# Moving the row-maximum transfers of a fused attention and feed-forward kernel from GpSimd's DMA queue to SyncE's

## The chip, the cores and the metric

The kernel runs on one core of one Trainium2 chip. The metric is the device time of one execution in microseconds (us); the time of a kernel is the median over its runs.

## The reference

The input is 128 sequences of 64 tokens with 128 features, and a context of the same shape. One layer of cross attention with 16 heads of width 8 is followed by a gated feed-forward step:

```python
x = x + _L0_xattn_ref(_layernorm(x), ctx, ctx, Wq, bq, Wk, bk, Wv, bv, Wo, bo)
x = x + _L0_ffn_ref(_layernorm(x), weight, bias, so_*, si_*)
# attention, per sequence and head
scores = einsum('bhqd,bhkd->bhqk', q, k) / sqrt(8)
ctx = einsum('bhqk,bhkd->bhqd', softmax(scores), v)
# feed-forward: two gates, each a softmax over 128 channels of which the 32 largest are kept
out_branch = top32(softmax(gate_out(x))) * (x @ weight)
in_branch = (top32(softmax(gate_in(x))) * x) @ weight
return out_branch + in_branch + bias
```

The gates have a batch normalisation over all tokens, so the feed-forward gates of any token need every token's attention first.

## The kernel before

The 128 sequences are cut into 16 groups of 8. In the first half of the program a loop over a step number t runs from -3 to 17 on every engine, and in step t each engine works on several groups at once: group t+3 is loaded and normalised, group t+2 gets its keys and queries, group t+1 is copied into the stacked layout, group t gets its row maxima, group t-1 its exponentials and values, group t-2 its residual and the input of the gates. The second half does the gates and the feed-forward step of the 16 groups.

**The row maximum and its way.** Queries and keys are split into three bf16 parts. `write_parts` (L228) writes the parts of a group from SBUF to a scratch tensor in HBM, two DMAs of 192 KB for keys and two for queries. `stack` (L240) reads them back, 12 DMAs of 64 to 192 KB, so that the parts lie under one another on 96 partitions of `kst` (keys) and `qst` (queries). `query_side` (L328) on TensorE forms the scores with queries as rows, VectorE takes the largest score of each row (`row_max`, L668), splits it in two bf16 numbers (`max_parts`), TensorE turns them (`turn_max`, L341), and ScalarE copies them out as the tile `mT` (`max_out`, L534). `max_rows` (L827) is a DMA of 16 KB that puts `mT` on partitions 96 to 99 of `qst`. Then `key_side` (L281) forms the scores again with keys as rows, on 100 partitions; the four added ones subtract the row maximum. ScalarE's exponentials (L501) and the products with the values (`values`, L295) follow.

**Two halves.** A group has four pairs of sequences. `max_rows(g, 0)` serves pairs 0 and 1, `max_rows(g, 1)` pairs 2 and 3. `key_side(g, 0)` waits for the first DMA, `key_side(g, 2)` for the second.

**What sets the order.** Every engine has its instructions in an order written by hand; an engine stops at a wait, and all that stands behind it stops too. In step t TensorE has in this order: `key_side(t-1, 0)`, `turn_max(t-1, 1)`, `key_side(t-1, 1)`, `out_proj(t-2, 1)`, `keys(t+2)`, `values(t-1, 0)`, `key_side(t-1, 2)`, then the `query_side` blocks of group t with the rest of group t-1 between them, `turn_max(t, 0)` after the fourth, `values_in(t)` (L363) after the fifth, and at the end `convolve` and `turn_x`. The semaphore `pe_v` counts `values_in`.

SyncE (SP) issues all other DMAs of this half. In step t: `load_x(t+5)`, `load_ctx(t+4)`, the 12 DMAs of `stack(t+1)`, `write_parts` of the keys of group t+2, `write_parts` of the queries of group t+2. `load_ctx(t+4)` waits for `pe_v` to count `values_in(t)`; it is left out once t+4 reaches 16. The DMA queue of SP and that of GpSimd (POOL) are two queues.

GpSimd has in step t: `max_rows(t-1, 1)`, the small operations of two `rstd`, `split_keys(t+2)` (L814 to L820), `add_bias(t+1)` (L806), `max_rows(t, 0)`.

Of the kernel before, what the change touches and what calls it, by code (L numbers as in the profile page):

```python
# [25 lines left out]
MROWS = 2 * ROWS  # L26
KROWS = MROWS + 4
# [13 lines left out]
def wait(eng, sem, value):  # L41

    if value > 0:
        eng.wait_ge(sem, value)


def build(nc, x, ctxT, wq, wk, wv, wo, bqk, bv, bo, bf, ffn_w, conv, gate_cols, lin_w, ident, minus_rows, out):
    with ExitStack() as ctx:
        def sb(name, shape, dt=F32):
            return ctx.enter_context(nc.sbuf_tensor(name, shape, dt))  # L50
# [4 lines left out]
        def sem(name):  # L55
            return ctx.enter_context(nc.semaphore(name))
# [6 lines left out]
        qst = [sb(f"qst{s}", [128, HEADS, HALF], BF16) for s in range(2)]  # L63
# [18 lines left out]
        mT = sb("mT", [64, 2, 128], BF16)  # L82
# [70 lines left out]
        m_moved = [[sem(f"m_moved{h}{s}") for s in range(2)] for h in range(2)]  # L153

        pe_xT, pe_q, pe_k, pe_v = sem("pe_xT"), sem("pe_q"), sem("pe_k"), sem("pe_v")
        pe_row, pe_col, pe_pv = sem("pe_row"), sem("pe_col"), sem("pe_pv")
# [4 lines left out]
        act_mT, act_exp, act_attnT = sem("act_mT"), sem("act_exp"), sem("act_attnT")  # L161
# [21 lines left out]
        def there(g):  # L183
            return 0 <= g < GROUPS

        def tile(tensor, g):
            return tensor[:, PAIRS * g:PAIRS * (g + 1), :]
# [7 lines left out]
        @block.sync  # L195
        def _(sp):
            def load_x(g):
                if g >= 4:

                    wait(sp, dve_ag1, g - 3)  # L200
                sp.dma_start(tile(xr, g), tile(x, g)).then_inc(x_in[g % 4], 16)

            def load_ctx(g):
                wait(sp, pe_v, g - CTX_RING + 1)
                sp.dma_start(cT[g % CTX_RING][:, :, :], ctxT[:, g]).then_inc(ctx_in[g % CTX_RING], 16)

            load_x(0)
            sp.dma_start(idf[:, :], ident).then_inc(id_in, 16)
            load_ctx(0)
            for dst, src in ((wk_sb, wk), (wq_sb, wq), (bqk_sb, bqk)):  # L210
                sp.dma_start(dst[:, :], src).then_inc(qk_in, 16)
            load_x(1)
            load_ctx(1)
            for dst, src in ((wv_sb, wv), (wo_sb, wo), (bv_wide, bv), (bo_row, bo), (conv_sb, conv), (gcol, gate_cols),
                             (wf_sb, ffn_w), (lin_sb, lin_w), (bf_row, bf)):
                sp.dma_start(dst[:, :], src).then_inc(rest_in, 16)
            for s in range(2):

                sp.wait_ge(gp_zero if s == 0 else dve_zero, 1)
                sp.dma_start(kst[s][MROWS:KROWS, :, :, :].rearrange("r h a t -> r (h a t)"), minus_rows).then_inc(rows_in, 16)  # L220
            load_x(2)

            def write_parts(g, parts, scratch, done, moved, ready):
                s = g % 2
                wait(sp, ready, 4 * g + 4)
                wait(sp, moved[s], STACK * (g // 2))
                for a in range(2):
                    sp.dma_start(scratch[s][a].rearrange("n c t -> c n t"),  # L228
                                 parts[:, :, a * HALF:(a + 1) * HALF]).then_inc(done[s], 16)

            def stack(g, scratch, done, moved, to_keys):
                s = g % 2
                wait(sp, done[s], WRITES * (g // 2 + 1))
                for a in range(2):
                    r = a * ROWS
                    for n in RUNS:
                        first = PARTS - n if to_keys else 0
                        src = scratch[s][a, first:first + n].rearrange("n (i h) t -> (n i) h t", h=HEADS)
                        dst = kst[s][r:r + n * DH, :, a, :] if to_keys else qst[s][r:r + n * DH, :, :]
                        sp.dma_start(dst, src).then_inc(moved[s], 16)  # L240
                        r += n * DH

            for t in range(FIRST, LAST + 1):
                if 3 <= t + 5 < GROUPS:
                    load_x(t + 5)
                if 2 <= t + 4 < GROUPS:
                    load_ctx(t + 4)
                if there(t + 1):

                    wait(sp, pe_col, 8 * t)  # L250
                    stack(t + 1, k_scratch, k_out, k_moved, True)
                    stack(t + 1, q_scratch, q_out, q_moved, False)
                if there(t + 2):
                    write_parts(t + 2, k_parts, k_scratch, k_out, k_moved, gp_split)
                if there(t + 2):
                    write_parts(t + 2, q_parts, q_scratch, q_out, q_moved, dve_split)

            for g in range(GROUPS):
                wait(sp, g2_sum, 4 * g + 4)
                sp.dma_start(tile(out, g), y_sb[g % 2][:, :, :]).then_inc(out_done[g % 2], 16)  # L260
            for s in range(2):
                sp.wait_ge(out_done[s], 16 * GROUPS // 2)
# [526 lines left out]
        def _(pool):  # L789
            def rstd(g, ag, ve, rs, nm, ready, out_sem, used):  # L790
                wait(pool, out_sem, 4 * g)
                wait(pool, ready, g + 1)
                pool.tensor_scalar(ve[:, :], ag[:, :, 1], LN_EPS, None, ALU.add).then_inc(out_sem, 1)
                wait(pool, used, g)
                wait(pool, out_sem, 4 * g + 1)
                pool.tensor_tensor(rs[:, :], ve[:, :], half_neg[:, :], ALU.pow).then_inc(out_sem, 1)
                wait(pool, out_sem, 4 * g + 2)
                pool.tensor_tensor(nm[:, :], ag[:, :, 0], rs[:, :], ALU.mult).then_inc(out_sem, 1)
                wait(pool, out_sem, 4 * g + 3)
                pool.tensor_scalar(nm[:, :], nm[:, :], -1.0, None, ALU.mult).then_inc(out_sem, 1)  # L800
# [8 lines left out]
            def split_keys(g):  # L809
                wait(pool, act_k, g + 1)  # L810
                if g >= 1:
                    wait(pool, k_out[(g - 1) % 2], WRITES * ((g - 1) // 2 + 1))
                wait(pool, gp_split, 4 * g)
                pool.tensor_copy(k_parts[:, 2, :], k32[:, :]).then_inc(gp_split, 1)  # L814
                wait(pool, gp_split, 4 * g + 1)
                pool.tensor_tensor(k_rest[:, :], k32[:, :], k_parts[:, 2, :], ALU.subtract).then_inc(gp_split, 1)
                wait(pool, gp_split, 4 * g + 2)
                pool.tensor_copy(k_parts[:, 1, :], k_rest[:, :]).then_inc(gp_split, 1)
                wait(pool, gp_split, 4 * g + 3)
                pool.tensor_tensor(k_parts[:, 0, :], k_rest[:, :], k_parts[:, 1, :], ALU.subtract).then_inc(gp_split, 1)  # L820

            def max_rows(g, hp):
                s = g % 2
                wait(pool, act_mT, 2 * g + hp + 1)

                wait(pool, pe_col, 8 * (g - 1))
                pool.dma_start(qst[s][MROWS:KROWS, :, hp * 128:(hp + 1) * 128], mT[:, hp, :]).then_inc(m_moved[hp][s], 16)  # L827

            pool.wait_ge(dve_half, 1)
            for t in range(FIRST, LAST + 1):  # L830
                if there(t - 1):
                    max_rows(t - 1, 1)
                if there(t - 2):
                    rstd(t - 2, ag2, ve2, rs2, nm2, dve_ag2, gp_rs2, act_ln2)
                if there(t + 3):
                    rstd(t + 3, ag1, ve1, rs1, nm1, dve_ag1, gp_rs1, act_ln1)
                if t == FIRST:
                    pool.memset(kst[0][:, :, :, :].bitcast(F32).rearrange("p h a t -> p (h a t)"), 0.0).then_inc(gp_zero, 1)
                    for s in range(2):
                        pool.memset(vx[s][:, :, :, :].rearrange("k p h v -> k (p h v)"), 0.0).then_inc(gp_zero, 1)  # L840
                    pool.wait_ge(gp_zero, 3)
                    for s in range(2):
                        for a in range(2):
                            ins = pool.memset(vx[s][a * SEQ:(a + 1) * SEQ, :, :, a * VW + DH], 1.0)
                        ins.then_inc(gp_ones, 1)
                    pool.wait_ge(gp_ones, 2)
                if there(t + 2):
                    split_keys(t + 2)

                if there(t + 1):  # L850
                    add_bias(t + 1)
                if there(t):
                    max_rows(t, 0)

            pool.wait_ge(dve_gate, GROUPS + 1)
            pool.tensor_scalar(gate_ab[:, 0:1], gate_ag[:, 1:2], BN_EPS, None, ALU.add).then_inc(gp_bn, 1)
# [10 lines left out]
            for t in range(0, GROUPS + 1):  # L867
                if there(t):
                    s = t % 2
# [5 lines left out]
                if there(t - 1):  # L875
                    g, s = t - 1, (t - 1) % 2
# [71 lines left out]
```

## Time and profile before

| | |
|---|---|
| median of 3 runs | 826.23 us |
| all runs | 828.96, 826.23, 824.19 us |
| profiled execution, its own time | 828.96 us |
| its span, first to last instruction | 827.2 us |
| mean granted clock of TensorE | 0.623 of full speed |
| TensorE matmul busy | 623.4 us (75%) |
| VectorE busy | 469.0 us (57%) |
| ScalarE busy | 359.7 us (43%) |
| GpSimd busy | 305.2 us (37%) |

The first half of the program ends at about 545 us of the span, the second takes the remaining 282 us. Times in the trace are microseconds from the start of the span. An engine's busy share is an average over both halves; what a wait costs is read from the chain of work and from TensorE's own waits in the half where it stands.

### The profile page before, as it was taken

How to read it: one execution, taken by the hardware profiler on the slowest of the kernel's cores; microseconds unless marked ns; L12 is line 12 of the kernel's file. 1: busy time of each engine (PE TensorE's matmuls, PEld its weight loads, DVE VectorE, ACT ScalarE, POOL GpSimd, SP SyncE). 2: the span in 40 equal slices, each digit the busy share in tenths (PEclk: the TensorE clock that was granted, in tenths of full speed). 3: DMA queues.
4: the chain of work that ended last, by engine and by line, in shares of the span. 5: the costliest groups of instructions: out<-in, count | busy, mean ns of one | idle time of the engine just before them, and what ended most of it. 6: DMA issues, size and time to landing. Idle time of an engine off the chain costs nothing.

```text
span 827.2 us, 15479 instructions
## 1 busy us (share of the span) xinstructions
PE 623.4 (75%) x5186; PEld 501.7 (61%) x5186; DVE 469.0 (57%) x2214; ACT 359.7 (43%) x995; POOL 305.2 (37%) x384
## 2 busy tenths in 40 slices
PE   1477898698988988988979998994575666757641
PEld 0156776586776766776767887872464545545431
DVE  6341444424524434344444343322999999999992
ACT  2332344333533433343434333325856565565653
POOL 4632224224044042141341221001265657566575
PEclk8555677857767677677777567555555555555555
DMA  6743724725616426336255532000000000000000
GB/s 129 157 90 86 141 47 99 131 45 110 117 41 129 81 65 141 57 87 130 40 109 100 98 64 36 3 2 1 1 17 22 14 27 13 27 13 14 26 13 26
DMA packets 63789, 52.70 MB, mean 64 GB/s; under 512 B 5525, under 2 KB 55894, under 8 KB 62166
## 3 DMA queue, kind: packets, MB, share of 16 engines
q1 hardware_dynamic: 62686, 51.17, 30.2%
q0 software_dynamic: 1024, 0.55, 0.4%
q8 instruction: 41, 0.67, 0.3%
q14 instruction: 38, 0.31, 0.1%
HBM read 34.38 MB, written 16.78 MB: 62 GB/s over the span
## 4 chain that ended last, share of the span: by engine, by line
PE 45%; DVE 29%; DMA 13%; issue 5%; ACT 4%; POOL 2%; SPq 2%; POOLq 0%; ACTq 0%; DVEq 0%
PE ps_pv L295 17%; DVE kst L780 15%; DMA qst<-mT 10%; DVE top_next L771 8%; PE ps_row L328 8%; PE ps_col L281 4%; PE ps_proj L363 3%; PE ps_proj L356 3%; DVE top_first L771 3%; PE ps_proj L378 3%; DMA qst<-q_scratch 2%; PE ps_mix L314 2%; PE ps_mix L306 2%; PE ps_turn L371 1%; SPq L240 1%
## 5 line engine op out<-in xcount | busy, mean ns | idle before, releaser
L668 DVE TENSOR_REDUCE m<-ps_row 128x8 f32<-128x512 f32 x128 | 85.6, 690 | 194.9 <-PE ps_row L328 194.9
L295 PEld LDWEIGHTS ps_pv<-vx,pT 128*64 128x64 f32 x2048 | 181.6, 187 | 11.7 <-ACT pT L501 9.3
L295 PE MATMUL ps_pv<-vx,pT 128*64 128x18 f32 x2048 | 183.3, 244 | 0.2 <-DVE attn L686 0.2
L827 POOL DMA_DIRECT2D qst<-mT x32 | 21.3, 665 | 303.0 <-ACT mT L534 303.0
L501 ACT ACTIVATE pT<-ps_col 128x512 f32<-128x512 f32 x128 | 69.4, 594 | 133.3 <-PE ps_col L281 133.2
L780 DVE MATCH_REPLACE8 kst<-top_next,kst 128x128 f32<-128x128 f32 x384 | 101.6, 289 | 0.0
L281 PE MATMUL ps_col<-qst,kst 100*128 100x64 bf16 x1024 | 57.2, 217 | 48.7 <-DMA qst<-mT 41.5
L328 PE MATMUL ps_row<-kst,qst 96*64 96x128 bf16 x1024 | 80.8, 298 | 10.4 <-DMA qst<-q_scratch 9.4
L281 PEld LDWEIGHTS ps_col<-qst,kst 100*128 100x128 bf16 x1024 | 48.7, 123 | 58.3 <-DMA qst<-mT 43.7
L328 PEld LDWEIGHTS ps_row<-kst,qst 96*64 96x64 bf16 x1024 | 55.8, 142 | 43.9 <-issue 28.8
L771 DVE MAX8 top_next<-kst 128x8 f32<-128x128 f32 x384 | 78.5, 289 | 0.0
L475 PE MATMUL ps_proj<-wf_sb,x2T 128*128 128x128 f32 x128 | 33.2, 441 | 49.1 <-ACT x2T L614 49.1
L475 PEld LDWEIGHTS ps_proj<-wf_sb,x2T 128*128 128x128 f32 x128 | 28.5, 327 | 55.5 <-ACT x2T L614 55.5
L682 DVE RECIPROCAL den<-ps_pv 128x32 f32<-128x32 f32 x32 | 11.4, 358 | 82.7 <-PE ps_pv L295 82.7
L608 ACT ACTIVATE kst<-kst,neg_max 128x128 f32<-128x128 f32 x128 | 39.1, 387 | 21.5 <-DVE kst L780 21.5
L485 PE MATMUL ps_pv<-idf,kst 128*128 128x128 f32 x64 | 17.8, 435 | 34.1 <-POOL kst L881 34.1
L490 PE MATMUL ps_mix<-wf_sb,q 128*128 128x128 f32 x128 | 33.2, 441 | 11.0 <-ACT q L633 11.0
L878 POOL TENSOR_TENSOR kst<-kst 128x1024 f32<-128x1024 f32 x16 | 37.7, 2357 | 4.1 <-ACT kst L608 4.1
L490 PEld LDWEIGHTS ps_mix<-wf_sb,q 128*128 128x128 f32 x128 | 28.5, 327 | 17.4 <-ACT q L633 17.4
L576 ACT ACTIVATE x2T<-ps_turn 128x512 f32<-128x512 f32 x16 | 9.6, 597 | 62.3 <-PE ps_turn L371 62.3
L874 POOL TENSOR_SCALAR neg_max<-top_first 128x4 f32<-128x4 f32 x32 | 7.1, 222 | 78.8 <-DVE top_first L771 78.8
L780 DVE MATCH_VALUE_LOAD kst<-top_next,kst 128x8 f32 x384 | 36.0, 94 | 0.0
(98 smaller groups left out, 1179.7 us busy)
## 6 DMA issues: line engine op xcount, KB each, us to landing
k_scratch<-k_parts SPq DMA_DIRECT2D x32, 192.0 KB, 7.4
q_scratch<-q_parts SPq DMA_DIRECT2D x32, 192.0 KB, 6.7
kst<-k_scratch SPq DMA_DIRECT2D x32, 192.0 KB
qst<-q_scratch SPq DMA_DIRECT2D x32, 192.0 KB
xr<-in_x_dram SPq DMA_DIRECT2D x16, 256.0 KB, 7.4
cT<-in_ctxT_dram SPq DMA_DIRECT2D x16, 256.0 KB, 2.8
kst<-k_scratch SPq DMA_DIRECT2D x32, 128.0 KB
qst<-q_scratch SPq DMA_DIRECT2D x32, 128.0 KB
```

The costliest lines, as they stand in the source:

```text
L281: mm = pe.matmul(ps_col[b][:, hh, :], k_cols(s, KROWS, h, p), qst[s][0:KROWS, h, p * SEQ:(p + 1) * SEQ], start=True, stop=True)
L295: mm = pe.matmul(pv_flat[pp * SEQ:(pp + 1) * SEQ, h * 2 * VW:(h + 1) * 2 * VW], pT[:, half % PT_RING, h % (HEADS // 2), :], vx[s][:, p, h, ...
L328: mm = pe.matmul(ps_row[b % 2][pp * SEQ:(pp + 1) * SEQ, hh, :, :], qst[s][0:MROWS, h, p * SEQ:(p + 1) * SEQ], k_cols(s, MROWS, h, p), star ...
L356: pe.matmul(ps_proj[:, :], wq_sb[:, :], xnT[:, :, :, :].rearrange("c a p s -> c (a p s)"), start=True, stop=True).then_inc(pe_q, 1)
L475: mm = pe.matmul(ps_proj[:, p * DIM:(p + 1) * DIM], x2T[:, p * 128:(p + 1) * 128], wf_sb[:, :], start=True, stop=True)
L490: mm = pe.matmul(ps_mix[:, p * DIM:(p + 1) * DIM], xsT[:, p * 128:(p + 1) * 128], wf_sb[:, :], start=True, stop=True)
L501: act.activation(pT[:, b % PT_RING, :, :], ps_col[b % 2][:, :, :], ACT.Exp, scale=SCALE).then_inc(act_exp, 1)
L608: ins = act.activation(part, part, ACT.Exp, bias=neg_max[s][:, n:n + 1])
L668: dve.tensor_reduce(m32[:, b // 4, :, 4 * j:4 * j + 4].rearrange("q a h -> q h a"), ps_row[b % 2][:, :, :, :], AX.X, ALU.max).then_inc(dve ...
L771: ins = dve.max(top[:, n, :], src)
L780: ins = dve.match_replace(picked[s][:, p, cols], top[:, n, :], src, PICKED)
L878: pool.tensor_tensor(expd[s][:, :, :], expd[s][:, :, :], picked[s][:, :, :], ALU.subtract).then_inc(g2_gate, 1)
```

## The change

Both calls of `max_rows` move from GpSimd's program to SP's. The DMA itself, its source, its destination, its waits (`act_mT`, `pe_col`) and its semaphore stay the same. `max_rows(t-1, 1)` becomes SP's first instruction of step t, ahead of `load_x(t+5)`. `max_rows(t, 0)` stands between the two `write_parts` of step t. On GpSimd nothing takes their place.

```diff
@@ SP
+            def max_rows(g, hp):
+                s = g % 2
+                wait(sp, act_mT, 2 * g + hp + 1)
+                wait(sp, pe_col, 8 * (g - 1))
+                sp.dma_start(qst[s][MROWS:KROWS, :, hp * 128:(hp + 1) * 128], mT[:, hp, :]).then_inc(m_moved[hp][s], 16)
+
             for t in range(FIRST, LAST + 1):
+                if there(t - 1):
+                    max_rows(t - 1, 1)
                 if 3 <= t + 5 < GROUPS:
                     load_x(t + 5)
...
                 if there(t + 2):
                     write_parts(t + 2, k_parts, k_scratch, k_out, k_moved, gp_split)
+                if there(t):
+                    max_rows(t, 0)
                 if there(t + 2):
                     write_parts(t + 2, q_parts, q_scratch, q_out, q_moved, dve_split)
@@ POOL
-            def max_rows(g, hp):
-                s = g % 2
-                wait(pool, act_mT, 2 * g + hp + 1)
-
-                wait(pool, pe_col, 8 * (g - 1))
-                pool.dma_start(qst[s][MROWS:KROWS, :, hp * 128:(hp + 1) * 128], mT[:, hp, :]).then_inc(m_moved[hp][s], 16)
-
             for t in range(FIRST, LAST + 1):
-                if there(t - 1):
-                    max_rows(t - 1, 1)
...
                     add_bias(t + 1)
-                if there(t):
-                    max_rows(t, 0)
```

SP before, around the border of two steps in the steady part of the loop (the last read of `stack`, the writes, then the next step's loads and its first reads):

```order
L240 DMA qst<-q_scratch 8x4096
L228 DMA k_scratch<-k_parts 128x3x256 x2
L228 DMA q_scratch<-q_parts 128x3x256 x2
L201 DMA xr<-in_x_dram 128x512
L205 DMA cT<-in_ctxT_dram 128x512
L240 DMA kst<-k_scratch 24x16x256
```

The same place of SP's program with the change:

```order
L240 DMA qst<-q_scratch 8x4096
L228 DMA k_scratch<-k_parts 128x3x256 x2
L247 DMA qst<-mT 4x16x128
L228 DMA q_scratch<-q_parts 128x3x256 x2
L247 DMA qst<-mT 4x16x128
L201 DMA xr<-in_x_dram 128x512
L205 DMA cT<-in_ctxT_dram 128x512
L240 DMA kst<-k_scratch 24x16x256
```

The first `qst<-mT` is half 0 of group t and now stands behind the whole of `stack(t+1)` and the key writes; the second is half 1, the first instruction of the next step.

GpSimd before, around the same border (the end of `split_keys`, `add_bias`, the two halves one behind the other, the next step's first `rstd`):

```order
L820 TENSOR_TENSOR k_parts<-k_rest,k_parts 128x512
L806 TENSOR_TENSOR xr<-xr,bo_row 128x512
L827 DMA qst<-mT 4x16x128 x2
L793 TENSOR_SCALAR ve<-ag 128x4
L796 TENSOR_TENSOR rs<-ve,half_neg 128x4
```

GpSimd with the change (ten lines further down in the file):

```order
L830 TENSOR_TENSOR k_parts<-k_rest,k_parts 128x512
L816 TENSOR_TENSOR xr<-xr,bo_row 128x512
L803 TENSOR_SCALAR ve<-ag 128x4
L806 TENSOR_TENSOR rs<-ve,half_neg 128x4
L808 TENSOR_TENSOR nm<-ag,rs 128x4
```

Both DMAs are gone there, with their waits; the rest stands in the same order.

## Rows read from the trace of the kernel before

**Rows 1.** The page: the whole span, and its chain of work by line.

```profile
span 827.2 us, 15479 instructions
...
PE ps_pv L295 17%; DVE kst L780 15%; DMA qst<-mT 10%; DVE top_next L771 8%; PE ps_row L328 8%; PE ps_col L281 4%; PE ps_proj L363 3%; PE ps_proj L356 3%; DVE top_first L771 3%; PE ps_proj L378 3%; DMA qst<-q_scratch 2%; PE ps_mix L314 2%; PE ps_mix L306 2%; PE ps_turn L371 1%; SPq L240 1%
```

**Rows 2.** TensorE's waits, 56 to 480 us: total, times, longest.

```profile
PE ps_col L281 <- DMA qst<-mT: 37.8, 12, 5.1
```

**Rows 3.** Timeline of SP, step 8: start, length, instruction, tiles, count.

```profile
310.33 0.35 SPq L205 DMA_DIRECT2D cT<-in_ctxT_dram  x1
310.78 4.31 SPq L240 DMA_DIRECT2D kst<-k_scratch  x6
...
317.57 0.92 SPq L228 DMA_DIRECT2D k_scratch<-k_parts  x2
320.89 0.89 SPq L228 DMA_DIRECT2D q_scratch<-q_parts  x2
```

**Rows 4.** Timeline of POOL, both transfers of group 8; in brackets the idle before.

```profile
308.11 0.70 POOL L827 DMA_DIRECT2D qst<-mT  x1 [7.49 <-ACT mT L534]
322.27 0.62 POOL L827 DMA_DIRECT2D qst<-mT  x1 [13.45 <-ACT mT L534]
```

**Rows 5.** Timelines of PE and ACT, `key_side(8, 0)` to `key_side(8, 2)`.

```profile
320.05 0.69 PE L281 MATMUL ps_col<-qst,kst 100*128 100x64 bf16 x16
...
328.10 0.71 PE L281 MATMUL ps_col<-qst,kst 100*128 100x64 bf16 x16 [2.41 <-DMA qst<-mT]
...
321.70 0.26 ACT L534 ACTIVATE mT<-ps_mix 64x128 bf16<-64x128 bf16 x1
```

**Rows 6.** Line L228, step 8's second key write, with issue-to-landing time.

```profile
L228 SPq DMA_DIRECT2D k_scratch<-k_parts x1: 490/490/490, 318.0 to 318.0; - x1
...
DMA to landing us min/median/max: 8.6/8.6/8.6
```

**Rows 7.** Line L827 over the whole span, all 32 transfers.

```profile
L827 POOL DMA_DIRECT2D qst<-mT x32: 620/662/851, 51.3 to 537.1; - x32
...
DMA to landing us min/median/max: 2.3/3.7/10.7
```

**Rows 8.** Timeline of SP, step 12, the first reads of `stack`.

```profile
429.54 4.26 SPq L240 DMA_DIRECT2D kst<-k_scratch  x6
```

**Rows 9.** Step 12: line L827, half 0 of group 12.

```profile
L827 POOL DMA_DIRECT2D qst<-mT x1: 701/701/701, 436.3 to 436.3; - x1
...
DMA to landing us min/median/max: 9.2/9.2/9.2
```

**Rows 10.** Timelines of POOL and PE, half 0 of group 14.

```profile
494.27 0.69 POOL L827 DMA_DIRECT2D qst<-mT  x1 [9.67 <-ACT mT L534]
...
504.99 0.71 PE L281 MATMUL ps_col<-qst,kst 100*128 100x64 bf16 x16 [2.51 <-DMA qst<-mT]
```

**Rows 11.** Step 0, the first of twelve: key writes, `key_side(0, 0)`, `key_side(0, 2)`.

```profile
L228 SPq DMA_DIRECT2D k_scratch<-k_parts x2: 392/440/489, 60.5 to 60.9; - x2
...
DMA to landing us min/median/max: 7.3/8.9/10.4
...
56.17 1.06 PE L281 MATMUL ps_col<-qst,kst 100*128 100x64 bf16 x16
68.06 1.04 PE L281 MATMUL ps_col<-qst,kst 100*128 100x64 bf16 x16 [4.00 <-DMA qst<-mT]
```

**Rows 12.** Step 11, the last of twelve: key writes and `key_side(11, 0)`.

```profile
L228 SPq DMA_DIRECT2D k_scratch<-k_parts x2: 386/437/488, 414.3 to 414.8; - x2
...
DMA to landing us min/median/max: 7.1/8.3/9.6
...
413.66 0.69 PE L281 MATMUL ps_col<-qst,kst 100*128 100x64 bf16 x16
```

**Rows 13.** Stretches: length, busy PE, PEld, DVE, ACT, POOL, then PE's granted clock.

```profile
320.00:322.00 2.00, 1.49 (x30) 1.21 (x29) 1.42 (x3) 2.00 (x6) 0.00 (x0) 1.00 0.76 151
330.00:332.00 2.00, 2.00 (x22) 2.00 (x21) 0.11 (x1) 0.00 (x0) 1.86 (x3) 0.50 0.00 0
```

## The prediction, made before the run

> **What bounds the kernel now.** I read the chain of work first, then TensorE's own waits, then one steady step of the loop on SP, POOL and TensorE, and last the landing times of single DMAs. The chain [rows 1] alternates between TensorE and one transfer, `qst<-mT`, which holds 10% of the span by itself. So in the first half TensorE is the bound, and the one thing that it repeatedly waits for is the DMA that the change moves. Its waits say how much: 37.8 us in 12 waits between 56 and 480 us [rows 2]. The reader is to see which of a group's two transfers it is. In step 8 half 0 is issued at 308.11 [rows 4] and needed at 320.05, where TensorE starts `key_side(8, 0)` without any wait [rows 5]: 12 us of room. Half 1 is issued at 322.27 and `key_side(8, 2)` sits 2.41 us until it has landed at 328.10. All 12 waits of that window are of half 1.
>
> Why does half 1 take 5.8 us to land, when the quickest of the 32 takes 2.3 [rows 7]? Because the DMA engines are full. SP starts the 12 reads of `stack` at 310.78, right behind `load_ctx`, which had waited for `values_in` [rows 3]. The second key write, issued at 318.0, lands 8.6 us later, at 326.6 [rows 6], 15.8 us after the first read was issued. This backlog, and not the queue that issues, sets the landing: in step 12 half 0 comes late enough to fall into it. Its reads start at 429.54 [rows 8], POOL issues at 436.34, and it lands 9.2 us later [rows 9], at 445.5, 16.0 us after the first read. In step 14 POOL issues at 494.27 and TensorE gets it at 504.99, after a wait of 2.51 us [rows 10]. POOL's queue is another queue than SP's, and it did not save these transfers from the backlog.
>
> **What goes: the wait for half 1.** With the change half 1 is SP's first instruction of a step. `mT` is ready at 321.96 (321.70 + 0.26) and SP is free at 321.78 (320.89 + 0.89), so in the old timing it would be issued at about 322.0, as before, and meet the same backlog. What takes its wait away is only that everything of that group comes later, as follows.
>
> **What comes: a wait for half 0.** SP can issue half 0 only where it stands: behind `load_ctx`, the 12 reads and both key writes, at 318.5 (317.57 + 0.92) [rows 3] instead of 308.11. That is 10.4 us later and in the middle of the backlog. TensorE wants it at 320.05. For its landing I take the landing of the key write just ahead of it on the same queue, 326.6. Bounds from the nearest rows: below, the quickest landing of the 32, 2.3 us, which would give 320.8 [rows 7]; above, the 10.7 us of the slowest, also [rows 7], which would give 329.2. The key write is nearest, being issued in the same half microsecond into the same queue, and POOL's transfer of step 12 gives the same distance from the first read within 0.2 us. So the wait in step 8 is 326.6 - 320.05 = 6.6 us.
>
> The same subtraction, landing of the second key write minus start of `key_side(t, 0)`, for the twelve steps 0 to 11, whose first and last are [rows 11] (60.9 + 10.4 - 56.17 = 15.1) and [rows 12] (414.8 + 9.6 - 413.66 = 10.7): 15.1, 9.8, 9.5, 11.0, 7.3, 8.1, 7.4, 8.7, 6.6, 7.7, 7.0, 10.7. Their sum is 108.9 us. It lies wholly on the path: TensorE has nothing ahead of `key_side(t, 0)` that it could do instead, and `turn_max(t, 1)`, `values`, and with them ScalarE and VectorE stand behind it. The next step's backlog does not move away from it either, since `load_ctx` waits for `values_in`, a fixed piece of TensorE work after `key_side(t, 0)`: the wait returns in full each step.
>
> **Half 1 then.** In step 8 `mT` for half 1 is ready 1.9 us after `key_side(8, 0)` starts (321.96 - 320.05), and TensorE arrives at `key_side(8, 2)` 5.6 us after it (328.10 - 2.41 - 320.05) [rows 5]. With `key_side(8, 0)` at 326.6, half 1 is issued at about 328.6, when the query writes of 320.89 are through too, and the quick landing of 2.3 us fits into the 3.7 us left. So the 37.8 us of waits go. I give back none of it.
>
> **From step 12 on.** There `load_ctx` is gone, the reads start earlier against TensorE, and half 0 lands at 445.5 already now without a wait. SP would issue it at 437.2 instead of 436.34, under 1 us later. In step 14 the move costs at most that too. I take nothing for steps 12 to 15, and 2 us as an upper bound.
>
> **GpSimd and SP.** POOL loses 32 issues of 0.66 us [rows 7] and the waits for them. It sits idle 7.49 and 13.45 us ahead of them, waiting for the very `mT` [rows 4]; its other work of the step was done before, and what comes next (the first `rstd`) needs the `residual` of VectorE, which is itself behind `key_side(t-1, 1)`. So it starts nothing earlier that anyone waits for: worth 0. SP gains 32 issues, bounded by its own rows for one DMA, 0.35 for the context and 0.46 for a write (0.92 / 2) [rows 3]; that lies in time which the wait above already covers. Behind SP's new wait for half 1 stand `load_x` and `load_ctx`; the first is five groups ahead, the second waits for `values_in` anyway, so neither costs.
>
> **The clock.** TensorE's granted clock is 1.00 in 320 to 322 and 0.50 in 330 to 332, after the idle time of 325.7 to 328.1 [rows 13, 5]; these are its two levels, 2.4 and 1.2 GHz. The longer idle time moves ahead of `key_side(t, 0)`, so the slow spell begins there. The work from `key_side(0)` to `key_side(2)` takes 5.6 us at the high level in step 8 and 7.9 us at the low one in step 0 (68.06 - 4.00 - 56.17) [rows 11]: 2.3 us more. In exchange the spell ends sooner, so what follows `key_side(t, 2)` gets a part of the high level that it lacks now. I set the two off against each other, and keep 2.3 us times 12, 27 us, on either side.
>
> **The sum.** 108.9 - 37.8 = +71.1 us on the profiled execution's 828.96 us (span 827.2), which gives 900. That execution is 2.7 us above the median of 826.2, so the forecast for the median is 897.
>
> **A rule weighed.** The Trainium skill (DMA: Bandwidth & Descriptors, Issuing engine by pattern) calls the queues of SyncE and ScalarE generally faster than GpSimd's and assigns simple loads and stores to SyncE. Here the page speaks for the change, and its result is the second rival. The same page (Why a DMA increments its semaphore by 16 and not by 1) says that a DMA issued from SP runs on as many engines as divide its slowest dimension, the lowest-numbered ones, so by it this DMA of 4 partitions would use 4; no row here tells engines apart, and it changes no term above, though it speaks for the upper side, because `stack`'s reads of 8 partitions would load the same low ones.
>
> **The rivals.**
> (a) The transfer slips past the backlog. Landing 2.3 us after issue, half 0 would reach TensorE at 320.8 in step 8, 0.8 us late, and in steps 0 to 3, 9 and 11, where the key write is issued later against TensorE, 3 to 8 us late; in all twelve about 33 us (the twelve ends of the key writes plus 2.3 us, minus `key_side(t, 0)`). Against that stand the 37.8 us that go, and, since a delayed step delays the next backlog with it, only the distance from `values_in` counts from step 1 on: about 11 us to landing plus 20.5 us of TensorE from `key_side(0)` to `values_in`, 31.5 us a step. A step now lasts 32.5 ((413.66 - 56.17) / 11) [rows 11, 12]. Step 0 adds 7.5, eleven steps give back 1 each, and the last wait for half 1 goes (4 us): 8 us less, about 818, faster. It decides if the landing in the backlog is under some 3.5 us. Against it are steps 12 and 14 [rows 9, 10], where another queue did not slip past.
> (b) Only issuing changes. If half 0 were hidden after all and only the issue were cheaper (0.66 against 0.35 to 0.46 us), 12 waits would each shrink by 0.2 to 0.3 us: 3 us, about 823, no change. It needs SP to get to half 0 before 313 or so, but the order of SP's program forbids this while `load_ctx` waits until 310.33.
> (c) Slower still. If half 0 lands only where the backlog as a whole ends, which is where half 1 lands now, 328.10 [rows 5] instead of 326.6, and the clock stays low besides, 12 times 1.5 us and 27 us come on top: about 942.
>
> **How the numbers follow.** Forecast 0.81, rival (a) 0.06, (b) 0.03, (c) 0.10. The predicted time is the forecast's, 897. Its own uncertainty: landing 1 us earlier or later in twelve steps, 12 us, and the clock, 27 us, which together rarely both go one way: 866 to 922. It leaves out (a), (b) and most of (c), so 2 in 10 at most. A measurement of this kernel can tell about 0.5% (4 us) from no change. Faster by more than that: (a), 0.06. Within: (b), 0.03. Slower: the forecast and (c), 0.91.
>
> **What would show it.** In the changed kernel's trace TensorE should wait for `qst<-mT` at the first `key_side` of a group and not at the third, 6 to 11 us in each of steps 1 to 11, some 110 us in all. SP should issue half 0 right behind the key writes, about 8 us after `load_ctx`, and it should take 7 to 9 us to land, half 1 below 3. A step should last 37 to 38 us instead of 32.5. The low clock should begin at the first `key_side`. The second half should keep its 282 us. The prediction is wrong if half 0 lands within 3 us, if TensorE's work from `key_side(0)` to `values_in` changes by over 2 us with the clock, or if half 1 still makes TensorE wait.

## The result, and the profile after

The changed kernel takes 903.11 us (median of 4 runs, 896.0 to 907.83), the kernel before 825.21 us (4 runs, 821.98 to 828.96). The ratio is 1.094, with a 95% interval of 1.084 to 1.104. The profiled execution took 896.31 us, 67 us more than the profiled one of before. Times are medians over all runs of a kernel; ratios leave out single runs more than 1.5% above the fastest of the same kernel.

The page of the changed kernel, its span and its chain of work by line, answers to [rows 1]:

```profile
span 894.5 us, 15479 instructions
...
PE ps_pv L305 15%; DVE kst L790 14%; DMA qst<-mT 12%; SPq L240 10%; DVE top_next L781 8%; PE ps_col L291 6%; PE ps_row L338 5%; PE ps_proj L373 3%; PE ps_proj L366 3%; DVE top_first L781 3%; PE ps_proj L360 2%; PE ps_mix L324 2%; SPq L228 1%; ACT gates L606 1%; DMA qst<-q_scratch 1%
```

A new entry has come into the chain: `SPq L240`, the issuing of `stack`'s reads, with 10% of the span, where it had 1%. Those instructions took no longer than before. They are in the chain because half 0 now stands behind them, and TensorE waits for half 0. `values_in` releases SP, SP issues its reads and key writes, then half 0, and half 0 releases TensorE: this loop has become the step.

TensorE's waits over the whole span (total, times, longest), to be held against [rows 2]:

```profile
PE ps_col L291 <- DMA qst<-mT: 96.8, 13, 13.3
```

Over the whole span before they were 41.5 us in 14 waits, so 55.3 of the 67.3 us that the span has grown are this one line. The timeline of SP around step 7 (start, length, instruction, tiles, count), answering to [rows 3]:

```profile
321.13 0.35 SPq L205 DMA_DIRECT2D cT<-in_ctxT_dram  x1
321.58 4.33 SPq L240 DMA_DIRECT2D kst<-k_scratch  x6
325.95 2.30 SPq L240 DMA_DIRECT2D qst<-q_scratch  x6
328.36 0.92 SPq L228 DMA_DIRECT2D k_scratch<-k_parts  x2
329.38 0.59 SPq L247 DMA_DIRECT2D qst<-mT  x1
331.69 1.60 SPq L228 DMA_DIRECT2D q_scratch<-q_parts  x2
341.44 0.58 SPq L247 DMA_DIRECT2D qst<-mT  x1
342.07 0.45 SPq L201 DMA_DIRECT2D xr<-in_x_dram  x1
```

and the same step on TensorE, answering to [rows 5], the four `key_side` calls of group 7:

```profile
339.52 1.04 PE L291 MATMUL ps_col<-qst,kst 100*128 100x64 bf16 x16 [8.51 <-DMA qst<-mT]
340.83 1.11 PE L291 MATMUL ps_col<-qst,kst 100*128 100x64 bf16 x16
346.18 0.72 PE L291 MATMUL ps_col<-qst,kst 100*128 100x64 bf16 x16
349.22 0.72 PE L291 MATMUL ps_col<-qst,kst 100*128 100x64 bf16 x16
```

Half 0 is issued at 329.38, 8.2 us after `load_ctx`, and TensorE gets it at 339.52: 10.1 us to land, 17.9 us after the first read. That is the longest of steps 0 to 11; in the others half 0 takes 6.8 to 9.3 us. Half 1, issued at 341.44, is there at 346.18 without a wait. The wait has moved from the third `key_side` to the first, and has grown.

The first and last of the twelve steps, answering to [rows 11, 12]:

```profile
70.20 1.04 PE L291 MATMUL ps_col<-qst,kst 100*128 100x64 bf16 x16 [13.32 <-DMA qst<-mT]
...
453.97 1.04 PE L291 MATMUL ps_col<-qst,kst 100*128 100x64 bf16 x16 [6.63 <-DMA qst<-mT]
492.03 1.04 PE L291 MATMUL ps_col<-qst,kst 100*128 100x64 bf16 x16 [7.07 <-DMA qst<-mT]
522.00 0.72 PE L291 MATMUL ps_col<-qst,kst 100*128 100x64 bf16 x16 [1.77 <-DMA qst<-mT]
```

Steps 0 to 11 have a wait each, 95.1 us in all; a step lasts 38.3 us ((492.03 - 70.20) / 11) instead of 32.5. The last line is step 12, the first without `load_ctx`: there the wait is down to 1.77 us, and no later step has one.

The clock in three stretches of step 7 (length, busy PE, PEld, DVE, ACT, POOL, then PE's granted clock, DMA share and GB/s), answering to [rows 13]:

```profile
334.00:336.00 2.00, 0.00 (x0) 0.00 (x0) 0.00 (x0) 0.00 (x0) 0.00 (x0) 0.50 0.82 215
...
340.00:342.00 2.00, 1.98 (x29) 1.68 (x27) 0.00 (x0) 1.76 (x5) 0.00 (x0) 0.50 0.01 2
...
346.00:348.00 2.00, 2.00 (x42) 1.93 (x41) 0.53 (x2) 1.09 (x2) 1.61 (x5) 1.00 0.03 8
```

From 334 to 336 no engine computes at all, while the DMA engines move 215 GB/s. The clock is at its lower level when TensorE resumes. In step 7 it is back at the upper one when TensorE reaches the third `key_side` (0.72 us for its 16 matmuls at 346.18). That holds for seven of the twelve steps; in steps 0, 1, 3, 6 and 8 the third `key_side` takes 1.04 us, as it does at the lower level.

### The profile page after: what moved, and what is told of

The parts are those of the page before. It is cut to its first block, busy times and chain, and to the rows that moved or that the text cites. A ratio compares the mean times of both kernels' runs of the same rounds, so it can differ in the third digit from the quotient of the medians.

```text
span 894.5 us, 15479 instructions
## 1 busy us (share of the span) xinstructions
PE 642.7 (72%) x5186; PEld 509.5 (57%) x5186; DVE 469.2 (52%) x2214; ACT 362.1 (40%) x995; POOL 283.8 (32%) x352
## 4 chain that ended last, share of the span: by engine, by line
PE 40%; DVE 27%; DMA 13%; SPq 12%; issue 3%; ACT 3%; POOL 1%; POOLq 0%; ACTq 0%; DVEq 0%
PE ps_pv L305 15%; DVE kst L790 14%; DMA qst<-mT 12%; SPq L240 10%; DVE top_next L781 8%; PE ps_col L291 6%; PE ps_row L338 5%; PE ps_proj L373 3%; PE ps_proj L366 3%; DVE top_first L781 3%; PE ps_proj L360 2%; PE ps_mix L324 2%; SPq L228 1%; ACT gates L606 1%; DMA qst<-q_scratch 1%
## 5 line engine op out<-in xcount | busy, mean ns | idle before, releaser
L803 POOL TENSOR_SCALAR ve<-ag 128x4 f32<-128x4 f32 x32 | 7.3, 227 | 454.9 <-DVE ag L670 453.8
L291 PE MATMUL ps_col<-qst,kst 100*128 100x64 bf16 x1024 | 60.5, 226 | 98.8 <-DMA qst<-mT 96.8
L291 PEld LDWEIGHTS ps_col<-qst,kst 100*128 100x128 bf16 x1024 | 50.8, 125 | 111.0 <-DMA qst<-mT 100.2
L704 DVE TENSOR_TENSOR xr<-xr,ps_mix 128x256 f32<-128x256 f32 x32 | 13.4, 420 | 111.1 <-PE ps_mix L324 111.1
L495 PE MATMUL ps_pv<-idf,kst 128*128 128x128 f32 x64 | 17.9, 435 | 34.1 <-POOL kst L880 34.1
L324 PE MATMUL ps_mix<-wo_sb,attnT 128*128 128x128 f32 x128 | 35.3, 424 | 0.0
```

The source lines that it names most:

```text
L291: mm = pe.matmul(ps_col[b][:, hh, :], k_cols(s, KROWS, h, p), qst[s][0:KROWS, h, p * SEQ:(p + 1) * SEQ], start=True, stop=True)
L324: mm = pe.matmul(ps_mix[:, pp * DIM:(pp + 1) * DIM], attnT[:, hp, pp, :], wo_sb[:, :], start=True, stop=True)
```

## The experiments

Two theories were to be told apart first. By the first, the loss comes from the place of half 0 in SP's program, behind `stack`'s reads, and from a backlog in the DMA engines. By the second, it comes from the queue: SP's queue would be slow for this transfer wherever it stands. All ratios are to the kernel before, run on the same chip. It took 819.92 us beside the first four runs below, 821.67 us beside the two with half 0 around the writes and the two with `load_ctx` at the end, and 818.29 us beside the other three, against 825.21 us beside the changed kernel. So runs are compared by their ratios; 1% is about 8 us.

### Only half 1 moved

```diff
@@ SP
+                if there(t - 1):
+                    max_rows(t - 1, 1)
                 if 3 <= t + 5 < GROUPS:
@@ POOL
-                if there(t - 1):
-                    max_rows(t - 1, 1)
```

> Only max_rows(t-1, 1) moves to SP, half 0 stays on GpSimd. Theory P (the place of half 0, behind stack's reads, is the whole cost): half 1 is issued at the same moment as before (about 322.0 in step 8) and meets the same backlog, so TensorE's waits for qst<-mT stay at about 40 us, nearly all at the third key_side, and the time is 825 us, within 5. Theory Q (SP's queue itself makes this small transfer slow, whatever its place): about half of the loss comes, 855 to 870 us, with the waits for half 1 grown to 80 us or more.

It took 830.92 us, ratio 1.019 (1.011 to 1.027). TensorE's waits for `qst<-mT` in its profiled execution:

```profile
PE ps_col L289 <- DMA qst<-mT: 46.9, 15, 8.0
```

The second theory's 855 is out. The cost is small, but it is not nothing as the first theory had it. The timeline of SP in its step 9 shows where a part may be:

```profile
355.38 0.92 SPq L228 DMA_DIRECT2D k_scratch<-k_parts  x2
356.40 1.13 SPq L228 DMA_DIRECT2D q_scratch<-q_parts  x2
357.63 0.59 SPq L247 DMA_DIRECT2D qst<-mT  x1
```

`mT` was ready at 355.24, and half 1 was issued at 357.63 only, because SP was still issuing the writes in front of it. The wait that followed was 4.64 us. From GpSimd, which had nothing to do, it went out 0.3 us after `mT`. This was read off one step and not tested by itself. Over the whole span the waits are only 5.4 us longer than the 41.5 us of the kernel before; the rest of the 1.9% (some 15 us) was not traced.

### Only half 0 moved

```diff
@@ SP
                     write_parts(t + 2, k_parts, k_scratch, k_out, k_moved, gp_split)
+                if there(t):
+                    max_rows(t, 0)
@@ POOL
-                if there(t):
-                    max_rows(t, 0)
```

> Only max_rows(t, 0) moves to SP, half 1 stays on GpSimd. Theory P: the whole loss, 895 to 910 us, TensorE waits 90 to 100 us for qst<-mT, all at the first key_side of a group; half 1 from GpSimd's queue lands in 2.3 to 3.5 us, since the backlog is over by then. Theory Q: half of the loss, 855 to 870 us.

It took 900.81 us, ratio 1.104 (1.095 to 1.114), as much as the changed kernel within the intervals: the whole loss. Its waits on TensorE, and the landing times of the 16 transfers of half 1 from GpSimd:

```profile
PE ps_col L289 <- DMA qst<-mT: 103.0, 14, 13.2
```

```profile
L835 POOL DMA_DIRECT2D qst<-mT x16: 692/701/851, 72.5 to 608.4; - x16
...
DMA to landing us min/median/max: 2.4/2.5/3.5
```

Half 1 lands in 2.5 us now, from the same queue that needed 5.8 in step 8 before. Nothing was done to it; it is issued after the backlog instead of within it. So the vanished wait for half 1 is a consequence of the new one, as the prediction had it, and not a gain that the change makes on its own.

### Both on GpSimd, half 0 issued late

```diff
@@ POOL, max_rows
                 wait(pool, act_mT, 2 * g + hp + 1)
+                if hp == 0:
+                    wait(pool, dve_m, 2 * g + 2)
```

> The kernel before, both halves on GpSimd's own queue, but GpSimd waits for VectorE's second max_parts of the group ahead of half 0, which is done at about 318.6 in step 8, close to the moment at which SP issues half 0 in the changed kernel. Theory R (the backlog lies in the DMA engines that all queues share): half 0 lands 7 to 9 us after issue, TensorE waits 80 to 110 us for it, 885 to 910 us. Theory S (the backlog is only the line in SP's own queue): half 0 lands in 2.3 to 4 us, TensorE waits 1 to 2 us a step, 820 to 840 us.

It took 907.33 us, ratio 1.109 (1.100 to 1.117). TensorE's waits, then step 7 and the same rows of step 12 on SP and POOL, each with the TensorE row that ends the wait:

```profile
PE ps_col L281 <- DMA qst<-mT: 104.0, 16, 11.6
...
314.47 4.27 SPq L240 DMA_DIRECT2D kst<-k_scratch  x6
318.79 2.31 SPq L240 DMA_DIRECT2D qst<-q_scratch  x6
321.55 0.93 SPq L228 DMA_DIRECT2D k_scratch<-k_parts  x2
322.87 0.70 POOL L829 DMA_DIRECT2D qst<-mT  x1 [15.80 <-issue]
324.59 0.89 SPq L228 DMA_DIRECT2D q_scratch<-q_parts  x2
...
330.19 1.04 PE L281 MATMUL ps_col<-qst,kst 100*128 100x64 bf16 x16 [7.22 <-DMA qst<-mT]
...
491.18 4.29 SPq L240 DMA_DIRECT2D kst<-k_scratch  x6
...
509.02 0.70 POOL L829 DMA_DIRECT2D qst<-mT  x1 [13.69 <-issue]
...
511.41 0.71 PE L281 MATMUL ps_col<-qst,kst 100*128 100x64 bf16 x16 [1.55 <-DMA qst<-mT]
```

This run decides between SP's queue and what the two queues share. No transfer of `mT` is on SP's queue, and with half 0 issued late in the step (in steps 0, 1, 4 and 5 up to 4.3 us earlier than on SP, in the others as there) the loss comes all the same. The transfer of step 7 takes 7.3 us and lands 15.7 us after the first read. In steps 0 to 11 TensorE waits 95.0 us for half 0, against 95.1 us in the changed kernel. A queue of its own gave half 0 no way past SP's reads. Steps 12 to 15 are the counter-proof in the same trace: the reads of step 12 start at 491.18, 17.8 us ahead of half 0, and half 0, from the same queue, lands in 2.4 us, as it does in each of these four steps. The issue there is still late, so these four waits (9.0 us in all) are lateness alone.

### Both on SP, half 0 ahead of the reads

```diff
                 if 2 <= t + 4 < GROUPS:
                     load_ctx(t + 4)
+                if there(t):
+                    max_rows(t, 0)
                 if there(t + 1):
...
                     write_parts(t + 2, k_parts, k_scratch, k_out, k_moved, gp_split)
-                if there(t):
-                    max_rows(t, 0)
```

> Both halves on SP as in the change, but half 0 stands right behind load_ctx and ahead of stack's 12 reads. Theory P: it is issued at about 310.7 in the old timing, ahead of the backlog, and has landed long before TensorE needs it; the waits fall back to those of half 1, some 40 us, and the time to 825 us, within 8 (in steps 12 to 14 stack's reads now wait for mT, up to 7 us later, which may add 3 to 8 us). Theory Q: still 880 us or more, since both transfers are still on SP's queue.

It took 856.17 us, ratio 1.046 (1.038 to 1.054). About half of the loss is gone with both transfers still on SP, but the 825 us expected (no loss) was missed by 4.6%, 31 us in plain time. TensorE's waits say why:

```profile
PE ps_col L291 <- DMA qst<-mT: 73.6, 14, 9.6
```

They are at the third `key_side` again, but longer than before. Half 0 itself takes 0.59 us to issue just ahead of the reads, so that the reads and all behind them come later. The next run tests this.

### Both on SP, half 0 ahead of load_ctx

```diff
+                if there(t):
+                    max_rows(t, 0)
                 if 2 <= t + 4 < GROUPS:
                     load_ctx(t + 4)
-                if there(t):
-                    max_rows(t, 0)
                 if there(t + 1):
```

> As e3_half0_ahead, but half 0 stands ahead of load_ctx, so that it has landed (issue at about 308.2, 2.3 to 2.8 us) before stack's reads begin, and the reads are not pushed back by its issue. e3 took 856 us, with half 1 landing later than in e1_half1_only (831 us). Theory V (in e3 half 0 pushed the reads back by its issue and lay among them on the DMA engines): the time falls to that of e1, 825 to 838 us, waits for qst<-mT under 50 us. Theory W (it is SP's wait for mT in steps 12 to 15, or two transfers on SP's queue as such): still 850 us or more.

It took 834.40 us, ratio 1.017 (1.009 to 1.024), and the waits fell to 50.1 us. With one place changed, half 0 goes out while SP would wait for `values_in` anyway, about 3 us before the reads begin. What is left is as much as half 1 alone costs (1.019). It is shown that the place just ahead of the reads costs 2.9% more than the place ahead of `load_ctx`, 24 us or 2.0 us a step. The two traces divide this in part: as a mean of steps 1 to 11, counted from the start of `values_in`, the reads start 0.7 us later (3.3 against 2.5 us) and half 1 lands 2.0 us later (21.4 against 19.4 us). So 0.7 us are the issue; why the transfers from the first read to half 1 take another 1.3 us with half 0 just ahead of them was not tested.

### Half 0 ahead of the key writes, and behind the query writes

```diff
                     stack(t + 1, q_scratch, q_out, q_moved, False)
+                if there(t):
+                    max_rows(t, 0)
                 if there(t + 2):
                     write_parts(t + 2, k_parts, k_scratch, k_out, k_moved, gp_split)
-                if there(t):
-                    max_rows(t, 0)
```

> The changed kernel with half 0 between stack's reads and the key writes. If the reads alone make the backlog that half 0 meets, it lands 0 to 1 us earlier than in the change (its issue is 1 us earlier) and the time is 893 to 905 us. If the 384 KB of key writes ahead of it on the same queue are part of it, it lands 2 to 4 us earlier, 12 times, and the time is 860 to 880 us.

```diff
-                if there(t):
-                    max_rows(t, 0)
                 if there(t + 2):
                     write_parts(t + 2, q_parts, q_scratch, q_out, q_moved, dve_split)
+                if there(t):
+                    max_rows(t, 0)
```

> The changed kernel with half 0 behind the query writes too. If the queue's line counts, half 0 lands behind another 384 KB, 1.5 to 3 us later per step, and the time is 920 to 940 us; if only the reads count, it stays at 900 to 910 us.

They took 887.26 us (ratio 1.082, 1.074 to 1.090) and 923.04 us (1.121, 1.110 to 1.133). The order is as a line of work would have it: ratios of 1.082, 1.094 and 1.121 with half 0 ahead of 384 KB, behind 384 KB and behind 768 KB of writes. The first distance, 1.1% or 9 us, is not settled by the times, since the intervals overlap. The traces show half 0 landing 17.6 us after the start of `values_in` instead of 18.8 (means of steps 1 to 11), 1.2 us earlier for an issue 1.0 us earlier, which is what was expected if the reads alone make the backlog. The time fell between its two expectations (893 and 880). So the reads make most of the backlog, and the share of the key writes is small or none. The second distance, 2.8% or 23 us, is no measure of 384 KB alone: behind the query writes half 0 also stands behind their wait for VectorE's split (`dve_split`), and in the changed kernel's step 7 they went out 2.3 us after half 0 (331.69 against 329.38).

### The backlog moved away from half 1: load_ctx behind everything

The reads of `stack(t+1)` wait on SP behind `load_ctx(t+4)`, which waits for `values_in(t)`. They themselves need only `key_side(t-1, 3)`, done 9 us earlier (301.3 against 310.3 in step 8). So `load_ctx` was moved to the end of the step, in the kernel before and in the changed one.

```diff
-                if 2 <= t + 4 < GROUPS:
-                    load_ctx(t + 4)
                 if there(t + 1):
...
                     write_parts(t + 2, q_parts, q_scratch, q_out, q_moved, dve_split)
+                if 2 <= t + 4 < GROUPS:
+                    load_ctx(t + 4)
```

> The kernel before (both halves on GpSimd), with load_ctx(t+4) moved to the end of SP's step. Theory R (one backlog, which starts with stack's reads): the reads no longer stand behind load_ctx's wait for values_in and start when key_side(t-1, 3) is done, about 9 us earlier against TensorE (301.3 instead of 310.8 in step 8). The backlog ends at about 317, ahead of key_side(t, 0) at 320, and half 1 lands in 2.3 to 3.5 us; TensorE's waits for qst<-mT fall from 41 us to under 8, and the time to 775 to 795 us. Rival U (the DMA engines have no slack, the backlog only moves to another transfer, such as half 0 issued at 308, or the reads are held up by the key writes of the step before): 815 us or more, with the waits at the first key_side or at L328.

> The changed kernel, both halves on SP, with load_ctx(t+4) moved to the end of SP's step. Theory R: half 0 is issued behind the key writes at about 309 in the old timing and lands at about 317, ahead of key_side(t, 0); the whole loss is gone and the time is that of e5_ctx_late within 10 us, 775 to 800. Theory Q' (SP's queue adds a cost of its own to each transfer, as the 11 us of e1_half1_only may be): 10 to 30 us above e5_ctx_late.

With both transfers on GpSimd it took 774.02 us, ratio 0.943 (0.935 to 0.951); its waits for `qst<-mT` are 13.6 us in 8, where under 8 us were expected. With both on SP, 774.41 us, ratio 0.942 (0.932 to 0.952). The two are the same within what can be told, and both are faster than either kernel of this case. TensorE's waits, of the one with both on SP:

```profile
PE ps_col L291 <- DMA qst<-mT: 15.5, 10, 4.7
```

and one step of its SP:

```profile
301.85 4.46 SPq L240 DMA_DIRECT2D kst<-k_scratch  x6
306.36 2.40 SPq L240 DMA_DIRECT2D qst<-q_scratch  x6
308.86 0.92 SPq L228 DMA_DIRECT2D k_scratch<-k_parts  x2
...
309.80 2.05 PE L373 MATMUL ps_proj<-wv_sb,cT 128*128 128x128 f32 x8
309.88 0.59 SPq L247 DMA_DIRECT2D qst<-mT  x1
```

The reads and the key writes are issued before `values_in` even starts, and the change's order of SP, which cost 78 us, costs nothing that these runs can tell (about 8 us). The backlog is not gone: in seven steps TensorE still waits for half 0, 0.9 to 4.7 us each. It only lies early enough to be nearly hidden. Thus the loss needs two things together: half 0 behind the reads, and the reads behind a wait for TensorE. Without the second it is gone; without the first, with half 0 ahead of `load_ctx`, the 2% are left that half 1 alone costs.

### Two further versions

Both start from the kernel before with `load_ctx` late. In the first, ScalarE issues both halves right behind its copy, and GpSimd none:

```diff
@@ ACT, max_out
                 act.activation(mT[:, hp, :], ps_mix[0:64, 0:64].bitcast(BF16), ACT.Copy).then_inc(act_mT, 1)
+                wait(act, act_mT, 2 * g + hp + 1)
+                wait(act, pe_col, 8 * (g - 1))
+                act.dma_start(qst[g % 2][MROWS:KROWS, :, hp * 128:(hp + 1) * 128], mT[:, hp, :]).then_inc(m_moved[hp][g % 2], 16)
```

> e5_ctx_late (load_ctx late), with both halves issued by ScalarE right behind its copy into mT instead of by GpSimd. Theory R: the landing is set by the DMA engines, the queue is worth only the 0.3 us from mT to the issue, against 32 issues of 0.4 to 0.6 us on ScalarE, which has idle time there: the time of e5_ctx_late (774) within 8 us. If the issue from GpSimd mattered by itself, 760 us or less.

It took 766.61 us, ratio 0.934 (0.925 to 0.943), the fastest of all, 0.9% or 7 us below the same kernel with GpSimd; since the intervals of the two overlap, that difference is not settled. The waits fell to 6.4 us in 4. In the second, GpSimd issues both halves again, and both loads stand between the writes, no longer at their old places:

```diff
                     write_parts(t + 2, k_parts, k_scratch, k_out, k_moved, gp_split)
+                if 3 <= t + 5 < GROUPS:
+                    load_x(t + 5)
+                if 2 <= t + 4 < GROUPS:
+                    load_ctx(t + 4)
```

> e5_ctx_late with load_x and load_ctx both between the key writes and the query writes, so that only the query writes stand just ahead of half 1. If what is left of half 1's wait (13.6 us in 8 waits) comes from the 512 KB of these two loads that are issued with it, it falls below 6 us and the time to 762 to 770 us. If it comes from the query writes alone, 770 to 780 us.

It took 775.52 us, ratio 0.946 (0.938 to 0.954), with 9.1 us of waits in 5. Of these 7.0 are step 0. From step 1 on 2.1 us are left, where the kernel with `load_ctx` at the end has 8.3. So the loads had a part in these waits, but the time did not follow them: it is that of `load_ctx` at the end, and neither the 762 to 770 us nor the waits below 6 us came that were expected if the loads were the cause. What took the place of the few microseconds is open.

## Why the prediction was right, and where its terms were off

**The bound and the backlog.** The reading that TensorE waits for half 1 because of the reads, whatever the queue, held: in the run with half 0 late on GpSimd the other queue made no difference, and with the reads early all but 13.6 us of the waits went. The landing of half 0 in the changed kernel, forecast at 7 to 9 us, is 6.8 to 10.1 us, 8.2 as a mean of the twelve.

**The wait for half 0.** Forecast for steps 0 to 11 was 108.9 us, measured 95.1. The subtraction took TensorE's arrival from the old trace. Landing was nearly right: 16.6 us after `load_ctx` as a mean of steps 1 to 11, against 16.9 in the twelve old rows. But TensorE needs 9.2 us from `load_ctx`'s release to the first `key_side` now, where the old rows give 8.4, so it arrives later and waits less. That is a mis-sized term: the old steps 2, 3 and 11 had this piece at a granted clock of 0.93 to 0.95, in 6.4 to 6.5 us; of the new ones only step 2 has it so (0.96, 6.5 us), while step 1 takes 7.6 us at 0.50, as it did before, and the other nine take 8.9 to 9.9 us at 0.54 to 0.62. The length of a step is hardly touched by this, because the landing counts from `load_ctx` and not from TensorE's arrival: 16.6 us of landing and 21.7 us of work (below) are the 38.3 us of a step, where the old rows give 16.9 and 21.1, 38.0 us.

**The wait for half 1.** The 37.8 us went as forecast, with none left in steps 0 to 11. That half 1 lands in under 3 us is measured only in the run with half 0 alone on SP (2.5 us); in the changed kernel TensorE comes to it 4.6 to 6.7 us after its issue and finds it there.

**The clock.** This was set to 0 with 27 us on either side. TensorE's busy time grew from 623.4 to 642.7 us for the same instructions, at a mean granted clock of 0.608 instead of 0.623. From the first `key_side` to `load_ctx`'s release it needs 21.7 us as a mean of the eleven steps without its waits, the old rows give 21.1: 0.6 us more a step, 7 us in all. The two directions that the prediction set off against each other are in it: from the first `key_side` to the third the work takes 7.6 us instead of 5.9, from there to the start of `values_in` 12.0 instead of 13.1. The 7 us, and the 9 of the piece above that are hidden under the wait for the DMA, are the clock's part. The mean hides one thing: the prediction called itself wrong if this work changed by over 2 us, and in four single steps it did: by 4.4 us in steps 6 and 8 (22.5 us to the start of `values_in` instead of 18.1), by 2.9 us in step 1, and by 3.3 us the other way in step 0. The term is small only because such steps nearly balance, and that part of the hit is luck. So the sum of waits and work came out: in step 11 TensorE is at its first `key_side` 78.4 us later than before (492.03 - 413.66), the forecast's terms give 75.4, the last wait for half 1 being still to come.

**From step 12 on.** Nothing was forecast, and a wait of 1.77 us came in step 12. Against it the old waits of steps 13 and 14 (1.24 and 2.51 us) are gone, which the prediction did not count. More came from the clock: from the first `key_side` to `values_in` TensorE needs 47.6 us in steps 12 to 14 together, at 0.70 to 0.89, instead of 53.3 without the waits at 0.55 to 0.74. So of the 78.4 us only 67.3 are left at the end, where the forecast gave back 4.3.

**GpSimd and SP.** Worth nothing on GpSimd, right: it now sits idle for 453.8 us ahead of its `rstd`, waiting for VectorE. SP's issue takes 0.59 us and not 0.35 to 0.46 as bounded, nearly GpSimd's 0.66. In the changed kernel this was covered, but in the run with half 0 ahead of the reads it was not.

**The rule weighed.** The assignment of plain transfers to SyncE in the Trainium skill (DMA: Bandwidth & Descriptors, Issuing engine by pattern) gave rival (b), no change, and the trace does not bear it out as a gain here. Its section Issuing engines are not separate DMA queues, by which DMAs of all engines interleave on the same 16 DMA engines, agrees with the run that had half 0 late on GpSimd: 7.3 us to land in step 7, from a queue with only the transfers of `mT` in it. In these runs the place in the issuing program decides, and the queue by itself is worth at most the 2% that half 1 costs on SP.

**The rivals.** (a) did not happen: no landing in the backlog under 6.8 us in steps 0 to 11. (c) did not either; its 1.5 us between the landing of the key writes and of half 1 were read off step 8, and over steps 1 to 11 of the old trace the two are only 0.2 us apart as a mean. The median came out at 903 where 897 was said; by the profiled executions it is 67 us where 71 was said.

## What to carry to other kernels

Before moving a small, urgent transfer to another queue, find the moment at which its new place is reached, and what is in flight then: here it landed with the bulk ahead of it, 16 KB in 6.8 to 10.1 us, and from another queue no sooner. When TensorE waits for a small DMA, look for the bulk transfers issued just before it and ask what their own issue waits for; here one load with a late condition held back twelve reads that had been ready for 9 us, and moving that load was worth 6%.

## What was not expected of the hardware

A 16 KB transfer in SP's queue just ahead of the 12 reads cost 2.9%, 24 us, over the same transfer ahead of `load_ctx`, some 2.0 us a step, three times its issue time of 0.59 us. A queue with nothing else in flight did not let a small transfer past another queue's reads: 7.0 to 10.5 us to land in steps 1 to 11, 2.4 us in steps 12 to 15. And TensorE's clock partly hid itself: of 19 us more busy time about 7 us lengthened the steps, and 9 us lay under the wait for half 0.
